# Cross-attention: weighted values ahead of the scores on TensorE

**Profile.** The page is one execution under the profiler, slowest core; times in us unless marked ns, Lnnn a source line. Parts: engine busy times, 40 slices in busy tenths (PEclk is TensorE's granted clock), DMA queues, the critical chain, the costliest instruction groups (busy, mean ns, idle before and its releaser), DMA issues.

```text
span 1588.2 us, 30983 instructions
## 1 busy us (share of the span) xinstructions
PE 1566.4 (99%) x11860; PEld 1267.1 (80%) x11860; DVE 1011.5 (64%) x2028; ACT 838.9 (53%) x1115; POOL 468.8 (30%) x354
## 2 busy tenths in 40 slices
PE   9999999999999999999999999999999999999997
PEld 8777777777777788888877888888887888888886
DVE  4435344443558677644357676644589999999995
ACT  3544544454455333453354333534448888888884
POOL 1243424434344545200004443200024322322321
PEclk8999999999999999999999999999999999999999
DMA  6110010101103100223332002325364455655522
GB/s 229 48 54 28 26 53 26 53 26 53 53 2 102 68 1 2 80 93 93 99 134 80 1 1 67 93 96 169 101 257 130 117 185 159 194 182 193 185 60 60
DMA packets 33749, 145.11 MB, mean 91 GB/s; under 512 B 4928, under 2 KB 5312, under 8 KB 24128
## 3 DMA queue, kind: packets, MB, share of 16 engines
q1 hardware_dynamic: 28576, 132.68, 24.4%
q0 software_dynamic: 5088, 11.28, 3.6%
HBM read 222.06 MB, written 12.85 MB: 148 GB/s over the span
## 4 chain that ended last, share of the span: by engine, by line
PE 92%; DVE 5%; ACT 1%; POOL 1%; issue 1%; DMA 1%; SPq 0%; DVEq 0%; POOLq 0%
PE banks L113 57%; PE banks L1886 10%; PE banks L2565 8%; PE banks L1000 5%; PE banks L121 3%; PE banks L1765 1%; DVE e_w L2460 1%; PE banks L939 1%; PE banks L958 1%; PE banks L1778 1%; PE banks L1871 1%; PE banks L925 0%; PE banks L2212 0%; PE banks L1930 0%; DMA wraw<-in_wa 0%
## 5 line engine op out<-in xcount | busy, mean ns | idle before, releaser
L2460 DVE TENSOR_TENSOR e_w<-e_raw,e_w 128x2048 fp32r<-128x2048 f32 x132 | 294.4, 2282 | 5.0 <-ACT e_w L2325 5.0
L113 PE MATMUL banks<-e_w,e_xT 128*128 128x512 f32 x1104 | 261.9, 392 | 0.0
L2325 ACT ACTIVATE e_w<-e_raw 128x2048 fp32r<-128x2048 f32 x132 | 250.4, 1919 | 10.2 <-PE banks L113 5.6
L113 PEld LDWEIGHTS banks<-e_w,e_xT 128*128 128x128 f32 x1104 | 205.1, 188 | 43.8 <-DVE e_xT L2412 0.5
L113 PE MATMUL banks<-x2T,fw 128*128 128x512 f32 x768 | 186.3, 392 | 0.0
L1886 PE MATMUL banks<-fw,hh 128*128 128x512 f32 x768 | 184.6, 390 | 0.5 <-DVE hh L1675 0.5
L113 PE MATMUL banks<-ctx,wk 128*128 128x512 f32 x768 | 178.5, 391 | 0.0
L1886 PEld LDWEIGHTS banks<-fw,hh 128*128 128x128 f32 x768 | 143.9, 188 | 30.6 <-DVE hh L1675 0.7
L113 PEld LDWEIGHTS banks<-ctx,wk 128*128 128x128 f32 x768 | 143.9, 189 | 29.3
L113 PEld LDWEIGHTS banks<-x2T,fw 128*128 128x128 f32 x768 | 143.0, 188 | 29.5
L2285 POOL DMA_INDIRECT acc_d<-A,token x21 | 81.4, 3874 | 249.2 <-ACT A L2352 249.2
(11 more groups left out here) (280 smaller groups left out, 2496.5 us busy)
## 6 DMA issues: line engine op xcount, KB each, us to landing
e_raw<-in_we SPq DMA_DIRECT2D x138, 1024.0 KB, 5.3
fraw<-in_wf SPq DMA_DIRECT2D x64, 512.0 KB, 3.6
ctxraw<-in_ctx SPq DMA_DIRECT2D x16, 1024.0 KB, 5.0
wraw<-in_wa SPq DMA_DIRECT2D x20, 512.0 KB, 4.9
X<-in_x SPq DMA_DIRECT2D x4, 512.0 KB
acc_d<-X SPq DMA_DIRECT2D x8, 256.0 KB, 4.5
xh_d<-A SPq DMA_DIRECT2D x8, 256.0 KB, 6.3
out<-acc_d SPq DMA_DIRECT2D x4, 512.0 KB, 5.7
```

The costliest lines, as they stand in the source:

```text
L113: last = nc.tensor.matmul(out, lhs(t, a), rhs(t, b), start=start and n == 0, stop=n == len(steps) - 1)
L2325: nc.scalar.activation(w[pos][:, 0, :, :], raw[pos][:, :, :], ACT.Copy).then_inc(m["w_hi"], 1)
L2460: nc.vector.tensor_tensor(w[pos][:, 1, :, :], raw[pos][:, :, :], r(w[pos][:, 0, :, :]), ALU.subtract).then_inc(m["w_lo"], 1)
```

**Timings so far.**

| | before |
|---|---|
| time, median of 3 (range) | 1587.34 us (1586.47 to 1589.28) |
| profiled execution, its time and its span | 1590.0 us, 1588.2 us |
| PE busy | 1566.4 us (99%) |
| PE weight load busy | 1267.1 us (80%) |
| DVE / ACT / POOL busy | 1011.5 / 838.9 / 468.8 us |
| mean granted TensorE clock | 0.994 of full speed |

**Reference program.**

```python
Q, K, V = proj(query, Wq, bq), proj(key, Wk, bk), proj(value, Wv, bv)
scores = jnp.einsum('bhqd,bhkd->bhqk', Q, K) / jnp.sqrt(jnp.float32(D_K))
scores = jnp.where(scores <= thr, NEG, scores)
attn = jax.nn.softmax(scores, axis=-1)
x = jnp.einsum('bhqk,bhkd->bhqd', attn, V)
x = x.transpose(0, 2, 1, 3).reshape(B, S, H * D_K)
return x @ Wo.T + bo
```

**Patch.** In the body of TensorE's program the calls of `attend` and `score` change places. The waits ahead of them stay where they are. In batches 0 and 1 there is no `attend` there, so 30 batches are affected; the last two calls of `attend`, behind the loop, are not touched.

```diff
                         last.then_inc(v_ps, 1)
-                        score(k)
                         if not (first and k < 2):
                             attend((k - 2) % BPT)
+                        score(k)
                         if final and k == 3:
                             pe.wait_ge(olast_ok, NB - 2)
                             turn_own(0, bank[6])
```

**Outcome.** Run time stayed within half a per cent, up by 0.17%.

| | before | after |
|---|---|---|
| time, median of 20 runs each | 1588.53 us | 1591.76 us |
| ratio of after to before, 95% interval | | 1.0017 (1.0009 to 1.0024) |
| span of the profiled execution | 1588.2 us | 1590.7 us |
| PE busy / weight load busy | 1566.4 / 1267.1 us | 1566.6 / 1265.5 us |

The change makes the kernel slower by about 2.7 us (0.0017 x 1588.5), within 1.4 to 3.8 us: a small loss, but outside its interval of nothing. One of the 20 runs of before was disturbed (3111.85 us) and is not in the ratio.

A forecast was written before the change was run, and what follows sets the result against it. The prediction took TensorE's own instruction stream to bound the kernel where the change acts. 0 in waits, 0 in work and about 0 at the edges, within 1.5 us, gave 1587.4 us, range 1584.6 to 1590.4.

The forecast's parts named there:

- TensorE bounds the stretch, with no wait in it: In 220 us of cross-attention TensorE is busy 220.00 us, so no wait or transfer shows between its instructions.
- Slack of the softmax chain, 2.56 us against 0.7 us: Softmax behind the scores starts about 0.7 us later; 2.56 us of slack in even batches, more in odd, keeps its end.
- 0 in waits: Term of the sum for the 30 swapped batches: the swap adds 0 us of waiting on TensorE.
- The edges sum to the same, within 0.05 us: Between swapped blocks and V products the 0.41 us gap only moves; error 0.05 us an edge pair, 1.5 us either way.
- The strongest way to slower: Full-width weight load behind the scores costs 0.15 us more, other edges return nothing: 4.5 us, 1591.8 us; chance of slower 0.13.

**Why the prediction was wrong.**

The prediction said no change, 1587.4 us (1584.6 to 1590.4); measured were 1591.76 us and a ratio of 1.0017 (1.0009 to 1.0024): slower, by about 2.7 us. The forecast started from 1587.34 us, the median of three runs of the kernel before; over 20 runs that median was 1588.53 us. So 1.2 us of the 4.4 us between forecast and measurement were there before any change.

**The main cause.** In the third batch of every iteration but the first, the output projection of the iteration before follows the second V product on TensorE and writes PSUM bank 7. Weighted values of two batches back lie in that bank, and VectorE's addition of the heads must read them first. In VectorE's program that addition stands behind the four thresholds of the scores and the five small steps of the softmax. The swap brings the weighted values forward by 0.65 us, which helps nothing, and puts the scores back by 0.7 us, and with them the thresholds and the addition behind them. The addition used to end 0.30 us ahead of the projection's first weight load. Now that load waits 0.51 us, seven times in the kernel. The stretch of cross-attention below runs from the first turn (the transposes of the softmax weights) to the second turn of the attention's own rows. With the swap in the third batch alone it was 433.00 us against 430.64 us before, and the time 1.0023 (1.0014 to 1.0032) of before. With the swap everywhere and that addition moved ahead of the thresholds it was 430.25 us, and 0.9994 (0.9986 to 1.0003). The delay alone is enough: with TensorE's order untouched and one idle addition of 0.69 us in front of the addition of the heads, in six iterations, the stretch was 1.42 us longer and the time 1.0013 (1.0003 to 1.0023) of before.

**TensorE bounds the stretch, with no wait in it.** Right for the kernel before: from 180 to 400 us its weight loads wait for no other engine. But the reason given, 220.00 us busy in 220, does not show it, as the kernel with the delayed addition has the same 220.00 us and four waits in them. Nor does that row show how near a wait is. What had to be read was each wait that TensorE's program has in the stretch.

**Slack of the softmax chain, 2.56 us against 0.7 us.** VectorE's part of the chain was to come 0.7 us later, and in an even batch it ends 2.56 us before ScalarE begins the exponentials. Right, and beside the point. The chain from the scores over the exponentials to the next turn stayed fed: in the kernel after the weight loads of the turn have the same 10.9 us idle in 32 times as before, all at the change of block.

**"0 in waits".** This is the step that failed: the waits were put at nothing, and seven waits of 0.51 us came, worth 2.5 us. The argument followed the data of the scores only. It did not ask what else stands on VectorE behind the thresholds, and the addition of the heads does, in program order, though it needs nothing from them. The projection's wait for it is in TensorE's program, fourteen lines below the swap, and 0.30 us of slack can be read from the trace of before (addition 202.04 + 0.29, load 202.63). A delay of 0.7 us less 0.30 us of slack gives about 0.4 us, a little under the 0.51 us of idle weight load; the projection pays 0.36 us, as the period with a projection goes from 21.58 to 21.94 us from turn to turn.

**The edges sum to the same, within 0.05 us.** Right in size. The 0.41 us gap behind the scores moved from the narrow load to the wide one, and the V product still starts 1.34 us after the first of the two blocks (1.35 before). With the swap in the 22 other places alone the stretch was 0.72 us shorter, 0.03 us a swap. The Trainium skill says in "TensorEngine Tiling (Array Packing)", Key Properties, that a change of tiling mode drains TensorE. The trace agrees where a wide product or the scores come first, with 0.35 and 0.41 us of idle weight load; behind the weighted values the trace has no such idle time for either follower, nor behind the turns.

**The strongest way to slower.** It was given as a dearer wide load behind the scores, 30 x 0.15 = 4.5 us. The outcome was on that side, but not for that reason: those loads cost nothing, and the loss lies in seven places with another cause.

**The sum as it came out.** Seven periods, each 0.36 us longer, are 2.5 us, and the 23 other swaps at -0.03 us are -0.7 us, together +1.8 us; the stretch became 1.79 us longer. The timed difference, 2.7 us (1.4 to 3.8), holds that.

The profiles also differ behind the stretch, where the programs are the same: from its end to the end of the span are 1083.6 us before and 1086.5 after. There the granted clock differs. Busy times by stretch, before and then after:

```profile
core 0: us, PE busy (x) PEld busy (x) DVE busy (x) ACT busy (x) POOL busy (x), PEclk, DMA share, GB/s
530.00:540.00 10.00, 7.07 (x67) 5.63 (x63) 5.79 (x12) 2.07 (x4) 4.44 (x4) 0.83 0.62 212
840.00:850.00 10.00, 8.17 (x96) 6.30 (x96) 6.82 (x12) 4.71 (x6) 5.22 (x6) 1.00 0.16 52
1160.00:1170.00 10.00, 9.27 (x82) 9.09 (x82) 7.75 (x34) 4.48 (x5) 0.02 (x1) 1.00 0.42 160
```

```profile
530.00:540.00 10.00, 7.10 (x57) 5.65 (x56) 6.25 (x13) 1.71 (x4) 4.01 (x4) 0.83 0.63 212
840.00:850.00 10.00, 8.18 (x71) 6.48 (x70) 6.00 (x11) 4.26 (x6) 4.73 (x5) 0.83 0.19 73
1160.00:1170.00 10.00, 9.63 (x72) 9.54 (x71) 6.03 (x28) 4.74 (x6) 0.77 (x1) 0.83 0.48 180
```

The column PEclk falls once before and three times after (0.83 is a mix of the two levels, 2.4 and 1.2 GHz). What TensorE did ahead of the two further falls does not tell the kernels apart: it was busy 18.77 us from 820 to 840 us and 20.00 us from 1140 to 1160 us in both. The other profiles go the same way: with three such falls 1086.5 us (swap in the third batch alone) and 1086.3 us (addition delayed), with two 1085.2 us (swap in the other batches), and with the addition moved ahead, where one fall is twice as deep (0.68), 1084.9 us. The runs of one kernel differ in this too: the 35 of the kernel before that were timed with the experiments go from 1585.31 us, at a mean granted clock of 0.997, to 1592.76 us at 0.993. Their mean clock was 0.9957, that of the 20 runs after 0.9950, which by the clock alone is an estimated 0.0007 x 1588 = 1.1 us. So the part of the timed loss beyond 1.8 us is of the size of the clock's share. Whether the change brings the clock down or the runs fell so is not shown.

**What to carry to other kernels.**

When a block on a saturated engine moves back, list everything that stands behind its consumer in the consumer's program order, and for each of those the slack to whoever waits for it; the data chain of the moved block is only one of them. A shared PSUM bank makes such a tie between two blocks that have no data in common. Where a swap is to bring a result out earlier, its consumer has to be moved forward with it: the weighted values were there 0.65 us earlier, and nobody read them earlier. Moving the addition forward with them took the wait away, and no gain beyond that shows in the times: 0.9994 (0.9986 to 1.0003) of before.

**What the runs showed of the hardware that was not expected.**

TensorE's busy time hides short waits. In the kernel with the delayed addition it is full from 180 to 400 us of the span, as before the change, although four waits of 0.38 us lie in it. Its busy times by stretch, and then the waits of its weight loads from 180 to 400 us:

```profile
180.00:400.00 220.00, 220.00 (x2508) 170.06 (x2507) 97.58 (x382) 102.53 (x165) 86.03 (x66) 1.00 0.13 46
```

```profile
PEld banks L113 <- DVE oT L708: 1.5, 4, 0.4
```

The matmuls in flight cover the gap in the record, but the period from turn to turn still grows by 0.27 us (21.58 to 21.85). Here the waits showed in the weight loads and in start-to-start distances. The Trainium skill says in "Perfetto Trace Analysis", Identifying the Most-Contended Engine, that matmul busy time is a poor measure of how close TensorE is to its roofline, because matmuls are pipelined, and names the busy share of the weight loads, beside the use of the peak rate, as what to take in its place. The trace agrees: the loads' busy time in those 220 us was 171.19 us before, and 171.27 and 171.37 us in the two swapped kernels without the wait, but 170.06 us with the addition delayed, and 170.02 and 169.83 us in the two swapped kernels with the wait.

Also, an idle weight load costs less than its length: 0.51 us of it cost 0.36 us, and 0.38 us cost 0.25 to 0.28 us.
